# Far values moved into free columns of the near operand, and constant query rows loaded instead of multiplied in

**Profile.** One profiled execution on the slowest core, in us unless ns is written; L12 is line 12 of the kernel. 1 busy time (PEld: TensorE's weight loads), 2 busy tenths in 40 slices (PEclk: granted clock), 3 DMA queues, 4 the chain that ended last, 5 costly groups with the idle time before them and its releaser, 6 DMA issues.

```text
span 96.8 us, 2993 instructions; the slowest of 8 cores (94.2 to 96.8 us)
## 1 busy us (share of the span) xinstructions
PE 90.4 (93%) x1304; PEld 74.4 (77%) x1304; DVE 62.9 (65%) x213; ACT 30.0 (31%) x66; POOL 6.2 (6%) x14
## 2 busy tenths in 40 slices
PE   6749999999999999999999999999999999699990
PEld 2127977676787876976768999998999988598860
DVE  0223355993024559979999596796999999992001
ACT  0520030067942311371896654336124200000000
POOL 7720020000000020000000000300000000000000
PEclk9999999999999999999999999999999999999999
DMA  0999940000007998990000000000000000001001
GB/s 21 201 238 244 324 162 7 0 0 7 7 0 237 298 257 285 343 317 14 0 7 3 7 0 0 0 7 0 0 10 0 0 0 0 0 7 54 0 0 54
DMA packets 5037, 7.53 MB, mean 78 GB/s; under 512 B 480, under 2 KB 3904, under 8 KB 4768
## 3 DMA queue, kind: packets, MB, share of 16 engines
q1 hardware_dynamic: 4304, 6.55, 22.5%
q10 hardware_dynamic: 720, 0.79, 3.1%
HBM read 7.08 MB, written 0.26 MB: 76 GB/s over the span
## 4 chain that ended last, share of the span: by engine, by line
PE 72%; DVE 19%; DMA 3%; issue 1%; ACT 1%; POOL 1%; POOLq 0%
PE banks L713 39%; PE banks L1035 8%; PE banks L1004 8%; PE banks L969 4%; DMA x_in<-x 3%; DVE probs L285 3%; PE banks L1022 3%; DVE hots L628 2%; DVE top_i L555 2%; PE banks L985 2%; PE banks L950 2%; PE banks L768 2%; PE banks L933 2%; DVE top_s L546 2%; DVE hots L618 1%; DVE hs L646 1%
## 5 line engine op out<-in xcount | busy, mean ns | idle before, releaser
L1004 PE MATMUL banks<-xn_t,down_sb 128*128 128x128 f32 x128 | 15.5, 277 | 0.0
L1004 PEld LDWEIGHTS banks<-xn_t,down_sb 128*128 128x128 f32 x128 | 14.8, 192 | 0.2 <-issue 0.2
L1035 PE MATMUL banks<-up_sb,hs 128*128 128x256 f32 x64 | 14.2, 381 | 0.0
L1035 PEld LDWEIGHTS banks<-up_sb,hs 128*128 128x128 f32 x64 | 12.0, 190 | 1.5
L373 ACT ACTIVATE probs<-banks 128x512 f32<-128x512 f32 x16 | 8.4, 601 | 3.4 <-PE banks L713 3.4
L409 ACT ACTIVATE hs<-banks 128x512 f32<-128x512 f32 x8 | 4.8, 595 | 9.3 <-PE banks L1004 9.2
L713 PE MATMUL banks<-q_op,k_op 32*32 32x128 f32 (+1 forms) x224 | 7.4, 284 | 0.0
L495 DVE TENSOR_REDUCE m_neg<-banks 128x4 f32<-128x640 f32 x8 | 6.5, 813 | 0.0
L486 DVE TENSOR_TENSOR q_op<-banks,small 128x512 f32<-128x512 f32 x4 | 2.8, 691 | 5.7 <-PE banks L713 5.7
L713 PEld LDWEIGHTS banks<-k_op,q_op 32*128 32x128 f32 x128 | 5.1, 186 | 1.7 <-issue 1.7
L713 PE MATMUL banks<-k_op,q_op 32*128 32x160 f32 (+2 forms) x128 | 6.3, 295 | 0.0
(11 more groups left out here) (104 smaller groups left out, 150.2 us busy)
## 6 DMA issues: line engine op xcount, KB each, us to landing
down_sb<-down_t SPq DMA_DIRECT2D x1, 2048.0 KB, 11.0
up_sb<-up SPq DMA_DIRECT2D x1, 2048.0 KB, 17.1
fwq_sb<-fwq SPq DMA_DIRECT2D x1, 512.0 KB, 6.7
ctx_sb<-ctx_t ACTq DMA_DIRECT2D x2, 128.0 KB, 5.8
x_in<-x SPq DMA_DIRECT2D x2, 128.0 KB, 5.6
wq_sb<-wq ACTq DMA_DIRECT2D x1, 256.0 KB, 5.2
wq_sb<-wq SPq DMA_DIRECT2D x1, 256.0 KB, 6.9
wo_sb<-wo SPq DMA_DIRECT2D x1, 256.0 KB, 6.0
```

The source lines that it names most:

```text
L1004: last = nc.tensor.matmul(banks[:, 4 + c % 2, i * T:(i + 1) * T], down_sb[:, k, a * NK:(a + 1) * NK], xn2_t[b][:, k, :], start=(k == 0), s ...
L1035: last = nc.tensor.matmul(up_ps[b][:, 0:HID], hs[b][:, a, :], up_sb[:, a, :], start=(a == 0), stop=(a == NI1 - 1))
```

**Timings so far.**

| | before |
|---|---|
| median of 3 runs | 98.55 us (97.96 to 99.22) |
| the profiled execution's own time | 98.61 us |
| its span, slowest core | 96.8 us (the eight cores: 94.2 to 96.8 us) |
| granted TensorE clock, median of each die | 0.999 and 0.999 |
| busy: TensorE | 90.4 us, 93% |
| busy: VectorE | 62.9 us, 65% |
| busy: ScalarE | 30.0 us, 31% |
| chain that ended last | PE 72%, DVE 19%, DMA 3% |

**Computes.**

```python
rel = pos[None, :] - pos[:, None]
bias = concat([slopes * rel, slopes * rel])
mask = concat([(delta >= 0) & (delta < 64), (delta >= 0) & (delta < 32)])   # delta = -rel
kcat, vcat = concat([rep(ssm_k), rep(k)]), concat([rep(ssm_v), rep(v)])
scores = einsum('bhqd,bhkd->bhqk', q, kcat) / sqrt(8) + bias
wei = softmax(where(mask, scores, -inf))
o = einsum('bhqk,bhkd->bhqd', wei, vcat) @ Wo
x = x + tanh(g_xattn) * o
x = x + tanh(g_ffn) * product_key_ffn(layernorm(x))
```

**Patch.** The far values of blocks 2 and 3 lose their own operand `v_far` and their own matmuls. They are put into columns 9 to 17 and 18 to 26 of block 0's near operand, which has 32 columns and used 9, each with its own column of ones, so that block 0's matmul writes the far sums into rows of their own. After the turning, VectorE copies these sums out of PSUM and adds them to those of blocks 2 and 3. Second, the constant rows of `query_rows` (identity and slopes) are loaded by DMA once in place of `less_base`; the matmul that brought them into PSUM for each group goes, and only the 8 rows of the maxima in each half of the partitions are copied, in two copies where there was one.

```diff
--- before.py
+++ after.py
@@ -61,6 +61,7 @@
 ROWS = 48
 MASKED = -1e30
 VW = 32
+VD = D + 1
 
 
 FH, FK, DK, NK, E = 4, 8, 64, 128, 2048
@@ -78,7 +79,7 @@
 C_ALL = C_GATE + 2
 
 
-def program(nc, x, ctx_t, wq, wk, wv, wo, fwq, keys_t, down_t, up, small_in, c_max, c_near, c_base, c_iota, out):
+def program(nc, x, ctx_t, wq, wk, wv, wo, fwq, keys_t, down_t, up, small_in, c_max, c_near, c_query, c_iota, out):
     st = ExitStack()
     with st:
         def sb(name, shape, dt=F32):
...
@@ -127,7 +127,6 @@
         q_op = per_batch(sb, "q_op", [128, NC, NBLK, NJ, QB])
         k_op = per_batch(sb, "k_op", [128, NC, KALL])
         v_near = sb("v_near", [128, B, NBLK, NKV, VW])
-        v_far = sb("v_far", [128, B, NKV, 2, VW])
         m_neg = per_batch(sb, "m_neg", [128, NKV, NBLK])
         m_parts = per_batch(sb, "m_parts", [128, NC, NBLK, 2, NG4], BF16)
         max_rows = sb("max_rows", [128, 2, 4 * 128], BF16)
@@ -142,6 +141,7 @@
         hot1 = [s[:, n2:n2 + n1].rearrange("p (q n e) -> p q n e", q=NG // 2, e=2) for s in hots]
         w_hot1 = [s[:, 0:3 * n1].rearrange("p (a q n e) -> p a q n e", a=3, q=NG // 2, e=2) for s in (first_weighed, in_probs)]
         o_raw = sb("o_raw", [128, NC, 512])
+        o_far = sb("o_far", [128, 2, NG4, VD])
         rden = per_batch(sb, "rden", [128, NC * NBLK * NG4])
         o_norm = per_batch(sb, "o_norm", [128, NBLK, 2, NKV, D])
         o_t = per_batch(sb, "o_t", [128, 2, T])
@@ -298,7 +298,8 @@
             for odd in range(2):
                 load(max_rows[64 * odd:64 * odd + ROWS, :, :], c_max[odd, :, :, :], max_rows_loaded)
             load(x_in[1][:, :], x[1, :, :], x_loaded[1])
-            load(less_base[:, :], c_base[:, :], base_loaded)
+            for odd in range(2):
+                load(query_rows[64 * odd:64 * odd + ROWS, :, :], c_query[:, :, :], base_loaded)
             for odd in range(2):
                 load(near_rows[64 * odd:64 * odd + ROWS, :, :], c_near[odd, :, :, :], near_rows_loaded)
             load(wo_sb[:, :, :], wo[:, :, :], wo_loaded)
@@ -316,20 +317,19 @@
         @block.gpsimd
         def _(pool):
             pool.memset(half_neg[:, :], -0.5).then_inc(pool_cleared, 1)
-            pool.memset(v_near[:, :, :, :, :], 1.0).then_inc(pool_cleared, 1)
-            pool.memset(v_far[:, :, :, :, :], 0.0).then_inc(pool_cleared, 1)
+            pool.memset(v_near[:, :, 1:NBLK, :, :], 1.0).then_inc(v_set, 1)
+            pool.memset(v_near[:, :, 0, :, :], 0.0).then_inc(pool_cleared, 1)
             pool.wait_ge(pool_cleared, 2)
-            pool.memset(v_near[0:KB, :, 0, :, :], 0.0).then_inc(v_set, 1)
-            pool.wait_ge(pool_cleared, 3)
-            pool.wait_ge(v_set, 1)
+            pool.memset(v_near[KB:128, :, 0, :, D:D + 1], 1.0).then_inc(v_set, 1)
             for i in range(len(FAR)):
-                pool.memset(v_far[QB * i:QB * i + QB, :, :, i, D:D + 1], 1.0).then_inc(v_set, 1)
+                at = VD * (i + 1)
+                pool.memset(v_near[QB * i:QB * i + QB, :, 0, :, at + D:at + VD], 1.0).then_inc(v_set, 1)
 
             def norm(b, var_sem, var_eps, rstd, rstd_sem):
                 pool.wait_ge(var_sem, b + 1)
                 pool.tensor_tensor(rstd[b][:, :], var_eps[b][:, :], half_neg[:, :], ALU.pow).then_inc(rstd_sem, 1)
 
-            pool.wait_ge(v_set, 3)
+            pool.wait_ge(v_set, 4)
             norm(0, var_ready, var_eps, rstd, rstd_ready)
             norm(1, var_ready, var_eps, rstd, rstd_ready)
             norm(0, var2_ready, var_eps2, rstd2, rstd2_ready)
@@ -350,19 +350,24 @@
             def v_copy(b):
                 act.wait_ge(v_projected, b + 1)
                 if b == 0:
-                    act.wait_ge(v_set, 3)
+                    act.wait_ge(v_set, 4)
                 v = v_ps[b].rearrange("p (w h d) -> p w h d", w=NBLK, d=D)
                 nc.scalar.copy(v_near[KB:128, b, :, :, 0:D], v[KB:128, :])
 
                 nc.scalar.copy(v_near[0:KB, b, 1:NBLK, :, 0:D], v[KB:128, 0:NBLK - 1])
 
                 for i in range(len(FAR)):
-                    last = nc.scalar.copy(v_far[QB * i:QB * i + QB, b, :, i, 0:D], v[3 * QB:128, i])
+                    last = nc.scalar.copy(v_near[QB * i:QB * i + QB, b, 0, :, VD * (i + 1):VD * (i + 1) + D], v[3 * QB:128, i])
                 last.then_inc(v_ready, 1)
 
             def less_copy(b, c):
+                if b == 0:
+                    act.wait_ge(base_loaded, 2 * 16)
                 act.wait_ge(less_filled, NC * b + c + 1)
-                nc.scalar.copy(query_rows[:, c, :], less_ps[b][c]).then_inc(less_ready, 1)
+                for odd in range(2):
+                    r = slice(64 * odd + R_LESS, 64 * odd + R_ALIBI)
+                    last = nc.scalar.copy(query_rows[r, c, :], less_ps[b][c][r, :])
+                last.then_inc(less_ready, 1)
 
             def near_exps(b, heads):
                 for kv in heads:
@@ -503,13 +508,21 @@
                 v.tensor_tensor(m_parts[b][:, c, :, 1, :], maxima_of, m_parts[b][:, c, :, 0, :], ALU.subtract).then_inc(max_split, 1)
 
             def less_copy(b, c):
+                if b == 0:
+                    dve.wait_ge(base_loaded, 2 * 16)
                 dve.wait_ge(less_filled, NC * b + c + 1)
-                v.tensor_copy(query_rows[:, c, :], less_ps[b][c]).then_inc(less_ready, 1)
+                for odd in range(2):
+                    r = slice(64 * odd + R_LESS, 64 * odd + R_ALIBI)
+                    last = v.tensor_copy(query_rows[r, c, :], less_ps[b][c][r, :])
+                last.then_inc(less_ready, 1)
 
             def att_normalise(b, c):
                 dve.wait_ge(o_filled, NC * b + c + 1)
                 n = NBLK * NG4
                 o = out_ps[b][c].rearrange("p (n d) -> p n d", d=VW)
+                own = o[:, FAR[0] * NG4:, 0:VD].rearrange("p (i g) d -> p i g d", g=NG4)
+                link(v.tensor_copy(o_far[:, :, :, :], o[:, 0:NG4, VD:3 * VD].rearrange("p g (i d) -> p i g d", i=2)))
+                link(v.tensor_tensor(own, own, o_far[:, :, :, :], ALU.add))
                 link(v.reciprocal(rden[b][:, c * n:(c + 1) * n], o[:, :, D]))
 
                 share = rden[b][:, c * n:(c + 1) * n].rearrange("p (n g) -> p n g", g=NG4).unsqueeze(3).broadcast_to([128, NBLK, NG4, D])
@@ -818,15 +831,10 @@
                 for n in range(NBLK):
                     max_window(b, p, n)
 
-            def less_rows(b, c):
-                less_constants(b, c)
-                less_maxima(b, c)
-
-            def less_constants(b, c):
+            def less_maxima(b, c):
 
                 if (b, c) == (0, 0):
                     pe.wait_ge(bident_ready, 1)
-                    pe.wait_ge(base_loaded, 16)
                     pe.wait_ge(max_taken, 2)
                 elif (b, c) == (0, 1):
                     pe.wait_ge(less_ready, 1)
@@ -834,15 +842,12 @@
                     pe.wait_ge(sims_ready, 1)
                 else:
                     pe.wait_ge(max_taken, NPAIR + 3)
-                mm(less_ps[b][c], less_base[:, :], bident[:, :].unsqueeze(1).broadcast_to([128, NBLK, 128]), start=True, stop=False)
-
-            def less_maxima(b, c):
                 pe.wait_ge(max_split, NC * b + c + 1)
                 for n in range(NBLK):
                     for odd in range(2):
                         at = 64 * odd + R_LESS
                         last = mm(less_ps[b][c][at:at + N_LESS, 128 * n:128 * n + 128], m_parts[b][:, c, n].rearrange("p a h -> p (a h)"), bident[:, :],
-                                  start=False, stop=True)
+                                  start=(n == 0), stop=True)
                 last.then_inc(less_filled, 1)
 
             def pieces(n):
@@ -918,11 +923,7 @@
                     cols = slice(n * 128, (n + 1) * 128)
                     for g4 in range(NG4):
                         last = mm(v_sum_ps[b][c][VW * g4:VW * g4 + VW, cols], v_near[:, b, n, NG4 * c + g4, :], probs[:, NG4 * c + g4, cols],
-                                  start=(n == 0), stop=(n not in FAR))
-                    if n in FAR:
-                        for g4 in range(NG4):
-                            last = mm(v_sum_ps[b][c][VW * g4:VW * g4 + VW, cols], v_far[:, b, NG4 * c + g4, n - 2, :], probs[:, NG4 * c + g4, 0:128],
-                                      start=False, stop=True)
+                                  start=(n == 0), stop=True)
                 last.then_inc(pv_done, 1)
 
             def outputs(b, c):
@@ -1045,13 +1046,13 @@
             max_both(0, 0)
             max_both(0, 1)
             near_windows(0, 0)
-            less_rows(0, 0)
...
@@ -1070,13 +1071,12 @@
             max_alone(1, 2)
             query(0)
             sub_keys(0)
-            less_rows(1, 0)
+            less_maxima(1, 0)
             max_alone(1, 3)
             near_windows(1, 0, 1)
             near_rest(1, 0)
             near_rest(1, 1)
             project_v(1)
-            less_constants(1, 1)
             near_windows(1, 2, 3, blocks=(1,))
```

(13 more changed lines are left out.)

**Effect.** Change in run time: +1.0%.

The kernel became slower: median 99.62 us (98.26 to 107.64, 20 runs) against 98.91 us (97.41 to 109.48, 20 runs) of the kernel before, a ratio of 1.0105 with a 95% interval of 1.0069 to 1.0142, about 1.0 us (0.7 to 1.4). The medians are over all runs; the ratios leave out slow ones, in which one die ran longer at a lower clock or which took over 1.5% more than the fastest. Forecast were 0.3 us less and a range up to 99.0 us.

What follows compares the result with a forecast made beforehand. TensorE (93% busy) was taken to bound the kernel up to 67 us, then VectorE to 85. Batch 0 keeps 0.3 us, batch 1's terms cancel (0.3 against 0.3, 0.9 against 0.9): 98.55 - 0.3 = 98.25, predicted 98.3 us, range 97.4 to 99.0.

Steps and rivals of the forecast that it cites:

- the doubled copies of the maxima's rows: Each copy of the maxima's rows becomes two of 512 columns, which gives each stage 0.55 us more latency.
- 0.3 us kept in batch 0: Batch 0: the normalisations take about 1.0 of 1.2 us won ahead of the turning of the outputs; about 0.3 stays.
- the maxima's rows of batch 1, called even: Batch 1: 0.3 us lost at the copies of the maxima's rows against 0.3 us won by removed constant products.
- what is taken off TensorE: On TensorE: at most 2.8 us won, about 1.8 from 64 far products and 1.0 from four constant products.
- the price of the new work: 0.55 us more per stage for doubled copies; some 0.5 us per normalisation for copy and add on VectorE.
- the normalisations of batch 1 end last: Batch 1: the second normalisation, 1.0 us longer, ends after TensorE is ready; 0.9 us won at far products is lost.
- The strongest way to the other side: VectorE's 2.0 us and the copies' latency all lie on the path, far products' time turns idle: 99.4 us.

**Why the prediction was wrong.**

The prediction expected 0.3 us less, as what would be left of 2.8 us taken off TensorE. The kernel takes about 1.0 us more (ratio 1.0105, 1.0069 to 1.0142). The main cause is the copy of the maxima's rows, which became two copies of 8 partitions by 512 columns: each takes 578 ns on ScalarE, where one copy of 128 partitions by 512 columns took 585 ns. The stretch compared here runs from the first maximum on VectorE to TensorE's last matmul, on cores without the stall described below. It takes 78.45 us before and 79.19 us with the whole change. With only the second copies left out of the changed kernel it takes 78.21 us, 0.98 us less, and less than before. With the rows half alone (constant rows loaded, maxima's rows copied in two pieces) it takes 79.04 us; with the values half alone (far values in free columns, a copy and an add on VectorE for each normalisation) 78.51 us.

**The step that failed: the doubled copies of the maxima's rows.** The prediction priced the second copy rightly, but its sum put it at nothing in batch 0 and called it even with the removed constant products in batch 1. The runs show 0.98 us on the path for it in all: 0.41 us in batch 0, 0.49 us ahead of batch 1's products with V, and 0.08 us within them.

**Wrong: 0.3 us kept in batch 0.** The step had 1.2 us won ahead of the turning of the outputs (0.9 for the far products, 0.3 for a constant product) and 1.0 us of them lost at the two normalisations; it wrote the 0.2 us that this leaves as about 0.3. In the changed kernel the raw sums (the products with V, not yet divided) are turned 0.70 us earlier and the normalised outputs 0.30 us later. The far products bring 0.87 us (raw sums at 12.92 us with the values half alone, 13.79 before). The constant products bring 0.24 us more (12.68 us with only the second copies left out of the changed kernel). The second copies take 0.41 us (13.09 in the changed kernel): the near scores of the second group of heads wait for a pair of copies on VectorE of 0.69 us each. The normalisations then take 1.00 us, the gain when the copy and the add are left out, as forecast; TensorE waits 0.98 us for them.

**Wrong: the maxima's rows of batch 1, called even.** The step set 0.3 us lost at the copies against 0.3 us won by the missing constant products. From the start of the sub-key scores of batch 0, the expert layer's first scores, to batch 1's products with V it is 9.42 us before, 9.86 us in the changed kernel and 9.37 us there without the second copies. So the constants bring 0.05 us and the second copies take 0.49 us, 0.44 us lost in all. The prediction named this wait, of the products with V for the copies of the values behind the doubled copy, and sized it too small; the gain that it set against it hardly came. In the first group of heads ScalarE was still copying the sub-key scores when the maxima's rows were ready, so being ready earlier won nothing: with the rows half alone they are ready 0.33 us earlier, counted from the start of the sub-key scores, and the copy starts 1.96 us after it, 1.94 us before. In the second group the maxima come from VectorE, 6.9 us after the start of the sub-key scores in the kernel before and with the rows half alone. From there ScalarE's copies take 1.17 us where one took 0.58 us, and the copies of the values behind them end 9.80 us after the start of the sub-key scores with the rows half alone, 9.28 us before.

**Right as an upper bound: what is taken off TensorE.** The forecast was at most 2.8 us, 1.8 for the far products and 1.0 for the constant ones. With both new costs left out (the second copies, and the copy and the add of the far sums), the stretch takes 76.40 us, 2.05 us less than before; most of what is missing is the constants in batch 1. TensorE's busy time fell from 90.4 to 88.6 us. Against these 2.05 us stand costs of 0.98 and 1.79 us.

**Right: the price of the new work.** Forecast were 0.55 us for each added copy and 0.5 us for the copy and the add of each normalisation. The second copy takes 0.58 us on ScalarE and 0.69 us on VectorE; copy and add of the far sums take 228 and 242 ns and, with the gaps between linked instructions, 0.54 us. The Trainium skill gives such a price: in "VectorE: DVE Perf Modes", section "The TRN2 errata — SBUF-src ops pay a fixed extra latency per instruction", a ScalarE operation from PSUM to SBUF is put at 172 cycles plus its columns at 1.2 GHz, which makes an estimate of 0.57 us for 512 columns. The trace agrees: 0.578 us for 8 partitions, 0.585 for 128.

**Right: the normalisations of batch 1 end last.** The forecast was that 0.9 us won there would be lost again. With the values half alone the raw sums are turned 0.74 us earlier and the normalised outputs at the same time as before. In the changed kernel TensorE waits 0.58 us for VectorE at this place, where it came 0.36 us after it before.

Sum for a core without the stall, by the forecast's terms: 0.3 us earlier was forecast. Batch 0 ended 0.30 us late and not 0.3 us early, which is 0.6 us off; the maxima's rows of batch 1 are 0.44 us off; the far products and normalisations of batch 1 are even within 0.01 us. That gives 0.75 us later; measured are 0.74. The strongest way to the other side that the prediction named, the copies' latency and VectorE's work on the path, is what happened in part: the normalised outputs bring a wait of 1.5 us in total that was not there before, but the far products' time did not turn into idle waits altogether. It brought 1.64 us, the difference between the kernel with the rows half alone and the changed kernel without the copy and the add.

**Not foreseen: a stall on some cores.** On four of the eight cores of the changed kernel TensorE ends another 0.2 to 1.1 us late, for a delay in the near scores of batch 1; on one it stands still for 0.82 us with no engine to wait for. How much of the kernel's loss this makes is not shown, since the 0.74 us of a core without it lie within the interval of the measured loss (0.7 to 1.4 us). The four are the cores on which a 16 KB load of instructions comes at 41 to 43 us, among 4 MB of bulk loads; on the four others it comes at 38.5 to 39.5 us, in the kernel before at 36.5 to 39.5. With the second 2 MB load held back until 50 to 53 us, all eight cores are level at 79.2 us, and the kernel takes 1.0061 of before (1.0016 to 1.0107). So the bulk load is shown to be a cause of the stall, by one profiled execution of each kernel; that the instructions are the link is inferred. In all five kernels with late cores the lateness rises with the time at which this load ends. The Trainium skill, in "Runtime: NRT & Kernel Launch", section "Instruction fetch mechanics", describes that an engine streams its instructions in 16 KiB blocks by a DMA queue of its own, with the cost mostly hidden. Here the blocks have that size; if they are the link, the cost was not hidden on these cores. Why the block came later in kernels with the values half (two to four of eight cores late, none before or with the rows half alone) stays open.

The load of the constant rows, 192 KB more at the start for 32 KB less, did not show: with the bulk load held back, the mean span of a core is 0.73 us above before (95.96 against 95.23 us), as much as the stretch after the first maximum explains.

**What to carry to other kernels.**

A copy over a few partitions cost as much here as one over all of them (578 ns for 8, 585 ns for 128, at 512 columns); cutting one wide copy into two narrow ones doubled its latency, though they move an eighth of the data. Before counting removed matmuls as a gain, ask at each place what TensorE waits for next: here 2.05 us came off the path, and the two halves put 2.77 us, on other engines, into the gap between the product and its next use. A cost that was priced has to be charged at every place where it occurs. Compare stages from a common event and not from the start of the span: single cores then agreed within 0.02 us, where the ratios of five or six runs had intervals of half a per cent and more to each side.

**What the runs showed of the hardware.**

A stall of TensorE without any releaser came with bulk loads in flight: 0.82 us in the changed kernel, and on one core of the kernel with both costs left out (the second copies, and the copy and the add of the far sums) the near scores of batch 1 came over 1.6 us late and the core ended 2.5 us behind the six level ones. It struck single cores, other ones in each of these kernels; the metric is the slowest core, so one late core is enough for it.

The time ahead of the first maximum scatters by core by 2.6 us in the kernel before, and one part of it is TensorE's clock: the same eight products took 1.05 us on one core and 1.92 us on another.
